# A graph-network layer on one core: another start-up order, and output banks that two engines fill with the bias

## The chip, the cores and the metric

One core of a Trainium2 chip runs the whole layer. The metric is device time in microseconds for one execution. Engines: TensorE (PE; its weight loads are PEld), VectorE (DVE), ScalarE (ACT), GpSimd (POOL) and the DMA queues of SP, ACT and POOL.

## The reference

```
h   = relu(layernorm(x))                       # x: 100000 x 128
z   = relu(concat(h[src], edge_attr) @ msg_w1 + msg_b1)    # 25000 edges
agg = segment_sum(z @ msg_w2 + msg_b2, dst)    # dst is sorted
u   = relu(concat(h, agg) @ upd_w1 + upd_b1)
out = x + u @ upd_w2 + upd_b2
```

All in fp32. Only nodes that are some edge's dst have an aggregate; the other rows of `agg` are zero.

## The kernel before

The work runs in G = 49 groups. A group is 2048 consecutive nodes (T = 16 tiles of 128 rows, in four quarters q = 0 to 3) and 512 consecutive edges (C = 4 tiles). The nodes are updated as if they had no edges. The rows of the edges' src and dst nodes are gathered from x (`xs`, `xd`); the messages are summed along the sorted edges by one scan on VectorE (L802), which holds the running sum per dst and starts afresh where the key changes (`mask`); the last edge of each dst then gives the corrected row, and these rows are scattered over the stored ones.

Every engine has its own program, written out by hand for all groups, and they meet at semaphores: an engine works strictly in the order written, so an instruction that waits holds all behind it.

- **GpSimd** issues all indirect transfers: for group g it issues the 4 + 4 gathers of group g+2 (L391), then the 4 scatters of group g-1 (L396), which wait for that group's edge sums (`v_oute`) and for its node rows to be stored (`s_store`).
- **SP** issues loads of x (L242), of edge attributes and the mask, and the stores of results.
- **VectorE**, in `group(i, k)`: statistics of the next group's tiles (L561), first output add (L778), variance (L656 to L665), the scan, the rest of the norm, nine norm tiles (L705) between the output adds, the add for the edge rows (L831). `with_c2` (L233, called from L702) adds the bias upd_b2 to half-quarters of x for quarters 0 and 1, four 256-column adds a group.
- **ScalarE** normalizes the other node tiles and all edge tiles and evacuates PSUM with relu.
- **TensorE** transposes, and multiplies in fp32. `output` (L887) writes u @ U2 for one quarter into one of two banks, `bO[0]` (quarters 0, 2) and `bO[1]` (1, 3). For quarters 2 and 3 and for the edges' bank `bE` it accumulates on a bias that a bf16 matmul of three bias parts (`bias`, L882) has put there.

At the start SP loads the dst keys (`dext`, one row of keys per group) and src, VectorE tests that the keys ascend, and TensorE brings the flag together. Each of SP, GpSimd and VectorE reads the flag and branches: were the edges unsorted, they would sort them first (VectorE counts ranks). In these inputs they are sorted and the branch jumps over that part. Then VectorE builds the index tables (`in_idx` for gathers; `starts`; `out_idx` and `row_idx` for scatters, the latter switched off if a count of edges beyond their group's nodes, `late`, is not zero), the first statistics, the bias parts, and enters the groups. At the end GpSimd scatters the last group's rows, reads the `late` flag and branches over the repair that it would need.

Of the kernel before, what the change touches and what calls it, by code (L numbers as in the profile page):

```python
# [6 lines left out]
def bass_preln_gnn(  # L7
# [58 lines left out]
    NT = T + 2 * C  # L66

# [3 lines left out]
    SW = EDGES // SB  # L71
    FLAT = 4 * SW + (4 + SB) * GE + 2
# [3 lines left out]
    with ctx:  # L76
# [21 lines left out]
        b1, b2, c1 = sb("b1", [D, 1]), sb("b2", [D, 3]), sb("c1", [D, 1])  # L98

        c2 = sb("c2", [3, 2 * D])  # L100
        c2_hi, c2_mid, c2_lo = (sb(n, [3, 2 * D], bf16) for n in ("c2_hi", "c2_mid", "c2_lo"))
        c2_rest, c2_rest2, c2_sum, c2_sum2 = (sb(n, [3, 2 * D]) for n in ("c2_rest", "c2_rest2", "c2_sum", "c2_sum2"))
        c2_parts = sb("c2_parts", [P, 4, D], bf16)
        vb_parts = sb("vb_parts", [P, D], bf16)
        ones_b = sb("ones_b", [P, GE], bf16)
        c2_rows = sb("c2_rows", [P, D])
# [39 lines left out]
        far_flag = sb("far_flag", [G, 1])  # L146

        sf, df, wf = hsT[0:G, :], hdT[0:G, :], zT[0:G, :]
        same_next, bad, first = (uT[n][0:G, :, :].rearrange("g c p -> g (c p)") for n in range(1, Q))
# [3 lines left out]
        starts = sb("starts", [P, G, C])  # L153
        row_idx = sb("row_idx", [P, G, C], i32)
# [9 lines left out]
        bM, bE = ps("bM"), ps("bE")  # L164


        s_x = [sem(f"s_x{s}") for s in range(R)]
        s_ea = [sem(f"s_ea{s}") for s in range(2)]
        s_src = [sem(f"s_src{s}") for s in range(R)]
# [17 lines left out]
        v_c2 = sem("v_c2")  # L187
# [5 lines left out]
        v_init = sem("v_init")  # L193

        r_blk, r_step, r_rank, r_row, r_scat, r_dma = (sem(n) for n in ("r_blk", "r_step", "r_rank", "r_row", "r_scat", "r_dma"))
# [9 lines left out]
        own_b = flat[0:G, base_f + GE:base_f + 2 * GE]  # L205
        part = flat[0:G, base_f + 2 * GE:base_f + 2 * GE + SB * GE].rearrange("p (b c) -> p b c", b=SB)
        rank = flat[0:G, base_f + (2 + SB) * GE:base_f + (3 + SB) * GE].bitcast(i32)
        attr_row = cmp_a[:, 0:DE]

# [8 lines left out]

        def node_rows(t, base):
            return t[bass.ds(base, GN), :].rearrange("(p t) d -> p t d", t=T)  # L220
# [7 lines left out]
        W_LOADS = 14 * 16  # L228

        def plus_c2(eng, t):  # L230

            n = t.shape[1]
            return eng.tensor_tensor(out=t, in0=t, in1=c2_rows[:, :].rearrange("p (a d) -> p a d", a=1).to_broadcast([P, n, D]),  # L233
                                     op=ALU.add)
# [5 lines left out]
        def _(sp):  # L240
# [3 lines left out]
            def load_keys(d):  # L244

                mid = bass.AP(tensor=d.tensor, offset=d.offset + GE - 1, ap=[[GE, LAST - 1], [1, GE + 2]])
                sp.dma_start(dext[1:LAST, :], mid).then_inc(s_dext, 16)
                sp.dma_start(dext[0:1, 1:GE + 2], d[0:GE + 1].rearrange("(a n) -> a n", a=1)).then_inc(s_dext, 16)
                sp.dma_start(dext[LAST:G, 0:GE + 1], d[EDGE_LAST - 1:EDGES].rearrange("(a n) -> a n", a=1)).then_inc(s_dext, 16)
# [4 lines left out]

            sp.wait_ge(s_fill, 2)
            load_keys(dst)
            load_src(src)
            load_x(0, 0)
# [3 lines left out]
            with sp.If(unsorted != 0):  # L262
                for b in range(SB):
                    if b:
                        sp.wait_ge(r_step, 4 * GE * b)
                    sp.dma_start(dst_blk, dst[b * SW:(b + 1) * SW].partition_broadcast(G)).then_inc(r_blk, 16)
# [15 lines left out]
                sp.wait_ge(s_dext, 96)  # L282
                sp.wait_ge(s_srow, 64)
            sp.wait_ge(s_dext, 48)
            sp.wait_ge(s_srow, 32)
            sp.sem_inc(s_sorted_keys, 1)
            load_x(GN, 1)
            load_x(2 * GN, 2)
# [4 lines left out]

            def load_edges(g, base, s):
                m = mask_dram[bass.ds(g, 1), :].rearrange("a n -> (a n)")
                sp.dma_start(mask[s][:, :], m.partition_broadcast(P)).then_inc(s_ea[s], 16)
                with sp.If(unsorted != 0):
                    sp.dma_start(ea[s][:, :, :], attr_rows(attr_sorted, base)).then_inc(s_ea[s], 16)
                with sp.If(unsorted == 0):
                    sp.dma_start(ea[s][:, :, :], attr_rows(edge_attr, base)).then_inc(s_ea[s], 16)  # L300

            load_edges(0, 0, 0)
            load_edges(1, GE, 1)

# [5 lines left out]
            def step(i, k):  # L310
# [8 lines left out]
                if not static or g + 2 <= LAST:  # L319
                    sp.wait_ge(p_ea, g + 1)  # L320
                    sp.wait_ge(v_run, g + 1)
                    load_edges(g + 2, EDGE_LAST if static and g + 2 == LAST else (g + 2) * GE, k % 2)
# [28 lines left out]
        def _(pool):  # L351
# [6 lines left out]
            pool.iota(gidx[:, :], pattern=[[0, 1]], base=0, channel_multiplier=1).then_inc(s_iota, 1)  # L358
            pool.memset(ident[:, :], 0.0).then_inc(s_ident, 1)
# [5 lines left out]

            pool.wait_ge(s_flag, 1)
            unsorted = pool.value_load(flags[0:1, 0:1])
            with pool.If(unsorted != 0):
                pool.iota(pos_blk, pattern=[[1, SW]], base=0, channel_multiplier=0,
                          allow_small_or_imprecise_dtypes=True).then_inc(r_iota, 1)  # L370
                pool.iota(own, pattern=[[1, GE]], base=0, channel_multiplier=0,
                          allow_small_or_imprecise_dtypes=True).then_inc(r_iota, 1)
                pool.wait_ge(r_rank, 1)
                pool.wait_ge(s_srow, 32)
                with pool.Fori(0, GE) as c:
# [11 lines left out]
                    carry_wait(1)  # L387

# [10 lines left out]
            pool.wait_ge(s_idx, 2)  # L399
            for g in range(AHEAD):  # L400
                gather(0, xs[g % R], g)
                gather(1, xd[g % R], g)
            pool.wait_ge(s_idx, 5)

            for g in range(G):
                n, old = g + AHEAD, g + AHEAD - R
                if n < G:
# [6 lines left out]
                    gather(1, xd[n % R], n)  # L414
                if g > 0:
# [3 lines left out]
            pool.wait_ge(v_oute, G)  # L419
            pool.wait_ge(s_store[LAST % R], 16 * (LAST // R + Q))  # L420
            for k in range(R):
                pool.wait_ge(s_scat[k], 16 * C * (LAST // R))
            scatter(LAST, out_idx)
            for k in range(R):
                pool.wait_ge(s_scat[k], 16 * C * (LAST // R + (k == 0)))

            pool.wait_ge(s_flag, 2)
            late = pool.value_load(flags[0:1, 1:2])
            with pool.If(late != 0):
                for k in range(R):  # L430
                    pool.wait_ge(s_keep[k], 16 * (LAST // R))
                with pool.Fori(0, LAST) as g:
                    pool.tensor_copy(o_idx[:, :], out_idx[:, g, :]).then_inc(s_oi, 1)
                    pool.dma_start(xd[0][:, :, :], erow_dram[bass.ds(g * GE, GE), :].rearrange("(p c) d -> p c d", c=C)).then_inc(s_back, 16)
# [3 lines left out]
                    for c in range(C):  # L438
                        pool.indirect_dma_start(out, bass.IndirectOffsetOnAxis(o_idx[:, c:c + 1], 0), xd[0][:, c, :], None,
                                                bounds_check=NODES - 1, oob_is_err=False).then_inc(s_late, 16)  # L440
                    pool.wait_ge(s_late, 16 * C * (g + 1))
                    carry_wait(1)


        @block.scalar
        def _(act):
# [22 lines left out]
            act.wait_ge(s_dext, 48)  # L469
            act.wait_ge(v_init, 4)  # L470
            for t, v in ((W2[:, :], msg_w2), (U1b[:, :], upd_w1[D:2 * D, :]), (b2[:, 0:1], col(msg_b2)), (b2[:, 1:2], col(msg_b2)),
                         (b2[:, 2:3], col(msg_b2)), (b1[:, :], col(msg_b1)), (c1[:, :], col(upd_b1)),
                         (W1a[:, :], msg_w1[0:D, :]), (W1b[0][0:DE, :], msg_w1[D:D + DE, :]), (W1b[1][DE:P, :], msg_w1[D:D + DE, :]),
                         (U1a[:, :], upd_w1[0:D, :]), (U2[:, :], upd_w2),
                         (c2[:, 0:D], upd_b2.partition_broadcast(3)), (c2_rows[:, :], upd_b2.partition_broadcast(P))):
# [6 lines left out]
            root(0, slice(0, T))  # L482
# [4 lines left out]
            nc.scalar.activation(c2[:, D:2 * D], bE[0:3, D:2 * D], ACT.Copy).then_inc(s_v, 1)  # L487
            act.wait_ge(s_v, 2)
            act.wait_ge(s_w, W_LOADS)

            act.wait_ge(p_hT, 1)
            relu_scaled(hT[0][:, :], bT[0][:, :]).then_inc(a_hT, 1)
            act.wait_ge(s_ln, LN)
            norm_tiles(0, 0, range(TV, T - 4))
            root(1, slice(T, NT))
            act.wait_ge(s_ln, 2 * LN)
            norm_edges(0, 0, range(NE))
# [6 lines left out]
            def group(i, k):  # L504
# [5 lines left out]
                nc.scalar.activation(eaT[:, :], bM[:, 0:2 * P], ACT.Copy).then_inc(a_ea, 1)  # L510
                act.wait_ge(p_hs, g + 1)
# [3 lines left out]
                relu_scaled(hT[0][:, :], bT[1][:, :]).then_inc(a_hT, 1)  # L515
                norm_edges(s, k % R, range(NE, 2 * C))
# [7 lines left out]
                norm_tiles(s, k % R, range(T - 2, T - 1))  # L524
                if more:
# [23 lines left out]
        def _(dve):  # L549
            nc.vector.memset(run[1][:, :], 0.0).then_inc(v_init, 1)  # L550
            nc.vector.memset(ones_b[:, :], 1.0).then_inc(v_init, 1)
            for h in range(2):
                nc.vector.memset(W1b[h][:, :], 0.0).then_inc(v_init, 1)
            nc.vector.memset(c2_parts[:, :, :], 0.0).then_inc(v_init, 1)
            nc.vector.memset(vb_parts[:, :], 0.0).then_inc(v_init, 1)
# [10 lines left out]
            dve.wait_ge(s_dext, 48)  # L566
# [8 lines left out]
            dve.wait_ge(s_flag, 1)  # L575
            unsorted = dve.value_load(flags[0:1, 0:1])
            with dve.If(unsorted != 0):
                dve.wait_ge(r_iota, 2)
                dve.wait_ge(s_iota, 1)
                nc.vector.tensor_copy(df[:, :], d_cur).then_inc(r_dma, 1)  # L580

# [407 lines left out]
```

## Time and profile before

| | |
|---|---|
| median of 3 runs | 812.94 us (811.4 to 816.03) |
| profiled execution | 812.64 us, of it 811.0 us span |
| granted TensorE clock, mean | 0.987 |
| busy: PE, DVE, ACT, POOL | 749.1 (92%), 717.1 (88%), 637.6 (79%), 588.1 us (73%) |
| HBM traffic | 206 GB/s over the span |

The span is what the profiler saw from the first to the last instruction; the time has 1.6 us more. Busy shares are averages over the span, so they say which engine is loaded, not which one ends a wait.

### The profile page before, as it was taken

What the parts mean: (1) busy time and instruction counts of PE and PEld (TensorE: products, weight loads), DVE (VectorE), ACT (ScalarE), POOL (GpSimd) and SP (SyncE); (2) the same over time, 40 slices, a digit from 0 to 9 for tenths busy, and PEclk for the clock granted to TensorE, in tenths of its full rate; (3) what the DMA queues carried; (4) which work ended last, traced back from release to release, by engine and by line L of the source; (5) the groups of instructions that cost most, each with busy time, mean ns of one, the idle gap of its engine ahead of it and who ended that gap; (6) DMA issues with size and microseconds to landing.
All of it is one profiled execution on the core that took longest, in us unless ns stands there. A gap on an engine that the chain in (4) does not pass through costs nothing.

```text
span 811.0 us, 15723 instructions
## 1 busy us (share of the span) xinstructions
PE 749.1 (92%) x4288; PEld 554.1 (68%) x4337; DVE 717.1 (88%) x2745; ACT 637.6 (79%) x1426; POOL 588.1 (73%) x598
## 2 busy tenths in 40 slices
PE   1399999999999999999999999999999999999991
PEld 1277777777777777777777777766776677677761
DVE  4699999999999999999999899998898989899861
ACT  0388888888888888888888888887888778788870
POOL 1777777777777777777777777777777777777742
PEclk9899999999999999999999999999999999999996
DMA  5436567566566576566566567566656665665521
GB/s 194 130 117 221 180 231 231 191 236 235 187 240 237 187 247 230 191 240 240 192 237 235 184 242 234 192 223 229 211 181 242 231 193 210 230 228 181 191 105 55
DMA packets 75207, 166.01 MB, mean 205 GB/s; under 512 B 39361, under 2 KB 46796, under 8 KB 62708
## 3 DMA queue, kind: packets, MB, share of 16 engines
q1 hardware_dynamic: 54558, 128.46, 44.9%
q0 software_dynamic: 18816, 36.12, 15.1%
q8 instruction: 35, 0.57, 0.3%
q10 hardware_dynamic: 1750, 0.46, 0.2%
q14 instruction: 48, 0.39, 0.2%
HBM read 90.58 MB, written 76.86 MB: 206 GB/s over the span
## 4 chain that ended last, share of the span: by engine, by line
POOL 48%; issue 25%; PE 17%; DMA 4%; DVE 4%; POOLq 0%; ACT 0%; DVEq 0%; SPq 0%
POOL out_dram L396 18%; POOL xs L391 15%; POOL xd L391 15%; PE bO L887 4%; PE bP L875 4%; PE bT L866 3%; DMA xd<-in_x_dram,in_idx 1%; PE bM L931 1%; PE bE L887 1%; PE bP L917 1%; DVE st L561 1%; PE bM L933 1%; PE bP L920 1%; DMA out_dram<-xd,row_idx 1%; DMA out_dram<-xin 1%
## 5 line engine op out<-in xcount | busy, mean ns | idle before, releaser
L391 POOL DMA_INDIRECT xs<-in_x_dram,in_idx x196 | 192.9, 984 | 74.5 <-issue 58.8
L396 POOL DMA_INDIRECT out_dram<-xd,row_idx x192 | 193.3, 1007 | 70.8 <-issue 58.0
L391 POOL DMA_INDIRECT xd<-in_x_dram,in_idx x196 | 196.9, 1005 | 61.0 <-issue 57.9
L887 PEld LDWEIGHTS bO<-U,uT 128*128 128x128 f32 x1568 | 198.1, 192 | 25.4 <-issue 23.4
L887 PE MATMUL bO<-U,uT 128*128 128x128 f32 x1568 | 206.9, 275 | 0.0
L875 PE MATMUL bP<-hT,U1a 128*128 128x512 f32 x392 | 202.7, 599 | 0.0
L453 ACT ACTIVATE y<-xin,shift,rstd 128x128 f32<-128x128 f32 x343 | 158.4, 491 | 0.0
L561 DVE BATCH_NORM_STATS2 st<-xin 128x6 f32<-128x128 f32 x784 | 155.6, 271 | 0.0
L501 ACT ACTIVATE uT<-bP,c 128x512 f32<-128x512 f32 x196 | 133.2, 680 | 20.0 <-PE bP L875 20.0
L778 DVE TENSOR_TENSOR xin<-bO,xin 128x512 f32<-128x512 f32 x196 | 133.4, 680 | 12.4 <-PE bO L887 10.6
L705 DVE TENSOR_SCALAR y<-xin,mean,rstd 128x128 f32<-128x128 f32 x441 | 135.7, 359 | 5.5 <-DVE rstd L684 0.5
L866 PE MATMUL bT<-ident,y 128*128 128x128 f32 x784 | 120.2, 276 | 14.2 <-ACT y L453 13.1
L866 PEld LDWEIGHTS bT<-ident,y 128*128 128x128 f32 x784 | 92.8, 142 | 47.0 <-ACT y L453 38.0
L448 ACT ACTIVATE hT<-bT 128x512 f32<-128x512 f32 x196 | 115.0, 587 | 4.7 <-PE bT L866 4.6
L875 PEld LDWEIGHTS bP<-hT,U1a 128*128 128x128 f32 x392 | 68.3, 191 | 52.8 <-issue 51.9
L464 ACT ACTIVATE ys<-xs,shift,rstd 128x128 f32<-128x128 f32 x196 | 80.8, 483 | 21.7 <-DVE shift L695 21.7
L464 ACT ACTIVATE yd<-xd,shift,rstd 128x128 f32<-128x128 f32 x196 | 85.6, 490 | 0.0
L233 DVE TENSOR_TENSOR xin<-xin,c_rows 128x256 f32<-128x256 f32 x196 | 80.4, 411 | 0.0
L802 DVE TENSOR_TENSOR_SCAN run<-mask,run,bM 128x512 f32<-128x512 bf16 x49 | 62.7, 1280 | 12.5 <-PE bM L933 12.4
L561 DVE BATCH_NORM_STATS2 st<-xs 128x6 f32<-128x128 f32 x196 | 42.1, 274 | 30.1 <-DMA xd<-in_x_dram,in_idx 30.1
L480 ACT ACTIVATE st_root<-st_v 128x24 f32<-128x24 f32 (+2 forms) x50 | 11.1, 222 | 70.7 <-DVE st_v L665 70.7
L887 PEld LDWEIGHTS bE<-U,ueT 128*128 128x128 f32 x392 | 51.5, 192 | 1.8
(106 smaller groups left out, 926.9 us busy)
## 6 DMA issues: line engine op xcount, KB each, us to landing
xin<-in_x_dram SPq DMA_DIRECT2D x49, 1024.0 KB
out_dram<-xin SPq DMA_DIRECT2D x48, 1024.0 KB, 4.1
erow_dram<-xd SPq DMA_DIRECT2D x48, 256.0 KB, 4.4
mask<-mask_dram SPq DMA_DIRECT2D x49, 128.0 KB
ea<-in_edge_attr_dram SPq DMA_DIRECT2D x49, 128.0 KB
xs<-in_x_dram,in_idx POOLq DMA_INDIRECT x196
xd<-in_x_dram,in_idx POOLq DMA_INDIRECT x196
out_dram<-xd,row_idx POOLq DMA_INDIRECT x192
```

The source lines that it names most:

```text
L391: pool.indirect_dma_start(t[:, c, :], None, x, bass.IndirectOffsetOnAxis(in_idx[:, g, n, c:c + 1], 0)).then_inc(s_src[g % R], 16)
L396: pool.indirect_dma_start(out, bass.IndirectOffsetOnAxis(table[:, g, c:c + 1], 0), xd[g % R][:, c, :], None, bounds_check=NODES - 1, oob_i ...
L448: return nc.scalar.activation(o, i, ACT.Relu, scale=SQD)
L453: last = nc.scalar.activation(y[s][:, j, :], xin[r][:, j, :], ACT.Identity, scale=rstd[s][:, j:j + 1], bias=shift[s][:, j:j + 1])
L464: last = nc.scalar.activation(tile[s][:, k, :], t[:, k, :], ACT.Identity, scale=rstd[s][:, T + j:T + j + 1], bias=shift[s][:, T + j:T + j ...
L501: nc.scalar.activation(uT[k][:, :, :].rearrange("d c p -> d (c p)"), bP[0][:, :], ACT.Relu, bias=c1[:, 0:1]).then_inc(a_u, 1)
L561: last = nc.vector.bn_stats(st[:, j, :], t[:, k, :])
L705: return V_.tensor_scalar(y[s][:, k, :], xin[r][:, k, :], mean[s][:, k:k + 1], rstd[s][:, k:k + 1], ALU.subtract, ALU.mult)
L778: V_.tensor_tensor(out=o, in0=bO[q % 2][:, :], in1=o, op=ALU.add).then_inc(v_out, 1)
L866: last = nc.tensor.transpose(bank[:, k * P:(k + 1) * P], t, ident[:, :])
L875: mm(bP[0][:, :], U1a[:, :], h[:, :], start=True, stop=True).then_inc(p_pre, 1)
L887: last = mm(bank[:, c * D:(c + 1) * D], u[:, c, :], U2[:, :], start=not biased, stop=not biased or c == 3)
```

## The change

Output banks: `with_c2` is dropped. Instead the whole bank is filled with the bias before TensorE accumulates: VectorE fills `bO[0]` for quarter 2, `bO[1]` for quarter 3 and `bO[0]` for the next group's quarter 0; ScalarE fills `bO[1]` for quarter 1. In group 0 quarters 0 and 1 and in every group the edges' bank still get the bias matmul.

Start: two short loads bring the src and dst indices of the first two groups; they are cast, transposed and copied into `first_idx`, and GpSimd gathers those groups before the sortedness flag. VectorE has no branch any more (GpSimd would count the ranks). ScalarE's queue loads x of group 0 first and then the weights; ScalarE builds `in_idx`. The big key load is cut in two. Statistics of the src rows go with those of the nodes, those of the dst rows come after. The edge attributes are loaded ahead of x for groups 1 and 2, the mask by itself. The rows and tables for the scatters are built inside groups 0 and 1 (`end_rows`, `scatter_tables`). The three bias parts lie on partitions 0, 32 and 64.

End: the `late` flag is read in group 1, and the branch stands ahead of the last scatter.

```diff
 # VectorE
-            def with_c2(g, r, piece):
-                dve.wait_ge(s_y, (Q - 1) * g + piece // 2 + 1)
-                dve.wait_ge(s_w, W_LOADS)
-                plus_c2(nc.vector, xin[r][:, 2 * piece:2 * piece + 2, :]).then_inc(v_c2, 1)
+            def seed(g, q):
+                dve.wait_ge(v_out, Q * g + q - 1)
+                V_.tensor_copy(quad_of(bO[q % 2]), c2_quad).then_inc(v_seed, 1)
...
                 add_out(g, k % R, 0)
                 if more:
                     ln_variance(g + 2, 1 - s)
+                seed(g, 2)
                 dve.wait_ge(p_m, g + 1)
...
                 add_out(g, k % R, 1)
+                seed(g, 3)
+                if g == 0:
+                    end_rows()
+                if g == 1:
+                    scatter_tables()
                 if more:
                     norm(g + 1, (k + 1) % R, 1)
-                    with_c2(g + 1, (k + 1) % R, 0)
                     norm(g + 1, (k + 1) % R, 2)
-                    with_c2(g + 1, (k + 1) % R, 1)
                 add_out(g, k % R, 2)
-                if more:
-                    with_c2(g + 1, (k + 1) % R, 2)
...
                 if more:
-                    with_c2(g + 1, (k + 1) % R, 3)
                     add_out(g, k % R, 3)
+                    seed(g, 4)
 # ScalarE
                 norm_tiles(s, k % R, range(T - 2, T - 1))
+                if g > 0:
+                    act.wait_ge(v_out, Q * g)
+                    nc.scalar.activation(quad_of(bO[1]), c2_quad, ACT.Copy).then_inc(a_seed, 1)
                 if more:
                     root(g + 2)
 # TensorE
-                wait(pe, v_out, Q * g)
-                output(bO[0], uT[0], False).then_inc(p_out, 1)
+                if g == 0:
+                    bias(bO[0], g)
+                    bias(bO[1], g)
+                wait(pe, v_seed, 3 * g)
+                output(bO[0], uT[0], g > 0).then_inc(p_out, 1)
...
+                if g == 1:
+                    pe.wait_ge(v_oute, 1)
+                    pe.wait_ge(s_idf, 1)
+                    index_columns(wf, bE).then_inc(s_idx_ps, 1)
+                    pe.wait_ge(s_bad, 2)
+                    mm(late_ps, ones[0:G, :], bad_sum[:, 1:2], start=True, stop=True).then_inc(s_late_ps, 1)
...
-                output(bO[1], uT[1], False).then_inc(p_out, 1)
-                pe.wait_ge(v_out, Q * g + 1)
-                bias(bO[0], g)
+                wait(pe, a_seed, g)
+                output(bO[1], uT[1], g > 0).then_inc(p_out, 1)
+                pe.wait_ge(v_seed, 3 * g + 1)
...
                 def update_edges():
                     wait(pe, v_oute, g)
+                    if g == 0:
+                        pe.wait_ge(s_starts, 1)
+                    if g == 1:
+                        pe.wait_ge(s_idx, 2)
+                        pe.wait_ge(s_late_flag, 1)
                     bias(bE, g)
...
-                pe.wait_ge(v_out, Q * g + 2)
-                bias(bO[1], g)
+                pe.wait_ge(v_seed, 3 * g + 2)
                 pe.wait_ge(a_u, Q * g + 4)
 # SP, first of all
+            for n, d in enumerate((src, dst)):
+                sp.dma_start(raw[n * AHEAD * C:(n + 1) * AHEAD * C, :],
+                             d[0:AHEAD * GE].rearrange("(m p) -> m p", p=P)).then_inc(s_raw, 16)
 # GpSimd
+            pool.wait_ge(s_first, 1)
+            first_gather(0, xs[0], 0, s_xs0)
+            first_gather(1, xd[0], 0, s_src[0])
+            first_gather(0, xs[1], 1, s_src[1])
+            first_gather(1, xd[1], 1, s_src[1])
             pool.wait_ge(s_flag, 1)
             unsorted = pool.value_load(flags[0:1, 0:1])
...
-            pool.wait_ge(s_idx, 2)
-            for g in range(AHEAD):
-                gather(0, xs[g % R], g)
-                gather(1, xd[g % R], g)
-            pool.wait_ge(s_idx, 5)
+            pool.wait_ge(s_in_idx, 2)
...
+                if g == 1:
+                    pool.wait_ge(s_idx, 2)
+                    pool.wait_ge(s_late_flag, 1)
+                    late = pool.value_load(flags[0:1, 1:2])
                 if g > 0:
                     pool.wait_ge(v_oute, g)
```

## Rows read from the trace of the kernel before

**Rows 1.** Stretches: us, then busy PE, PEld, DVE, ACT, POOL, clock, DMA
```profile
75.10:180.00 104.90, 104.53 (x609) 78.12 (x615) 99.64 (x383) 90.05 (x203) 80.08 (x82) 1.00 0.63 215
...
630.00:760.00 130.00, 124.51 (x714) 91.53 (x720) 118.11 (x456) 106.20 (x238) 99.83 (x100) 1.00 0.64 210
```

**Rows 2.** Timeline of VectorE: start us, length us, instruction [idle before]
```profile
48.35 1.27 DVE L802 TENSOR_TENSOR_SCAN run<-mask,run,bM 128x512 f32<-128x512 bf16 x1
...
61.83 0.69 DVE L778 TENSOR_TENSOR xin<-bO,xin 128x512 f32<-128x512 f32 x1 [0.38 <-PE bO L887]
...
63.57 1.28 DVE L802 TENSOR_TENSOR_SCAN run<-mask,run,bM 128x512 f32<-128x512 bf16 x1 [0.41 <-PE bM L933]
...
67.00 0.68 DVE L778 TENSOR_TENSOR xin<-bO,xin 128x512 f32<-128x512 f32 x1
...
425.74 1.28 DVE L802 TENSOR_TENSOR_SCAN run<-mask,run,bM 128x512 f32<-128x512 bf16 x1 [0.41 <-PE bM L933]
...
788.28 1.28 DVE L802 TENSOR_TENSOR_SCAN run<-mask,run,bM 128x512 f32<-128x512 bf16 x1 [1.24 <-PE bM L933]
```

**Rows 3.** Timeline of GpSimd: first gathers of groups 0, 4, 48; first scatter
```profile
17.04 1.73 POOL L391 DMA_INDIRECT xs<-in_x_dram,in_idx  x1 [15.13 <-DVE in_idx L622]
...
61.75 1.02 POOL L396 DMA_INDIRECT out_dram<-xd,row_idx  x1 [2.85 <-DMA out_dram<-xin]
...
66.95 0.99 POOL L391 DMA_INDIRECT xs<-in_x_dram,in_idx  x1 [0.30 <-issue]
...
755.72 0.99 POOL L391 DMA_INDIRECT xs<-in_x_dram,in_idx  x1 [0.31 <-issue]
```

**Rows 4.** Timeline from 414 to 418 us, GpSimd and VectorE
```profile
414.46 0.94 POOL L391 DMA_INDIRECT xd<-in_x_dram,in_idx  x1 [0.31 <-DMA out_dram<-xd,row_idx]
414.69 1.11 DVE L705 TENSOR_SCALAR y<-xin,mean,rstd 128x128 f32<-128x128 f32 x4
...
415.71 1.23 POOL L391 DMA_INDIRECT xd<-in_x_dram,in_idx  x1 [0.30 <-issue]
415.71 0.41 DVE L233 TENSOR_TENSOR xin<-xin,c_rows 128x256 f32<-128x256 f32 x1
...
416.64 0.68 DVE L778 TENSOR_TENSOR xin<-bO,xin 128x512 f32<-128x512 f32 x1
...
417.24 0.41 DVE L233 TENSOR_TENSOR xin<-xin,c_rows 128x256 f32<-128x256 f32 x1
...
417.24 1.23 POOL L391 DMA_INDIRECT xd<-in_x_dram,in_idx  x1 [0.30 <-issue]
```

**Rows 5.** Timeline of ScalarE, one group
```profile
410.63 0.22 ACT L480 ACTIVATE st_root<-st_v 128x24 f32<-128x24 f32 x1 [1.06 <-DVE st_v L665]
...
412.57 0.72 ACT L532 ACTIVATE ueT<-run,c 128x512 f32<-128x512 f32 x1
```

**Rows 6.** Chain that ended last, up to 50 us: start us, us, what
```profile
1.76 6.12 DMA flat<-in_dst_dram
...
10.49 3.46 issue
...
26.56 6.66 DMA xd<-in_x_dram,in_idx
...
37.03 0.29 DVE c_hi L745
...
41.21 1.34 DVE xin L233 x4
```

**Rows 7.** The same chain from 755 us on
```profile
765.27 4.98 DMA xd<-in_x_dram,in_idx
...
775.39 0.22 PE bO L882
...
794.30 2.04 DMA out_dram<-xin
```

**Rows 8.** Instructions of line 429: count, length ns, first and last start
```profile
L429 POOLq COMPARE_BRANCH  x1: 45/45/45, 803.6 to 803.6; - x1
```

More of the change, by code:

```diff
@@ L145, in bass_preln_gnn @@
         lastg = sb("lastg", [G, 1])
-        far_flag = sb("far_flag", [G, 1])
-        sf, df, wf = hsT[0:G, :], hdT[0:G, :], zT[0:G, :]
-        same_next, bad, first = (uT[n][0:G, :, :].rearrange("g c p -> g (c p)") for n in range(1, Q))
+        base_row, consts = sb("base_row", [G, 1]), sb("consts", [G, 5])
+        dkey = hdT[0:G, :]
+        raw = run[0][0:FIRST, 0:P].bitcast(i32)
+        rawf = run[0][0:FIRST, P:2 * P]
         bad_sum = sb("bad_sum", [G, 2])
@@ L208, in bass_preln_gnn @@
         attr_row = cmp_a[:, 0:DE]
+        sf, df, wf, same_next, bad, first = (part[:, n, :] for n in range(6))
         def wait(eng, s, count):
@@ L226, in col, with quad_of @@
             return v.rearrange("(n a) -> n a", a=1)
[L228 to L234, printed above, removed]
+        WV_LOADS, W_LOADS = 5 * 16, 8 * 16
+        c2_quad = c2_rows.rearrange("p (a d) -> p a d", a=1).to_broadcast([P, 4, D])
+        def quad_of(bank):
+            return bank[:, :].rearrange("p (a d) -> p a d", a=4)
         block = ctx.enter_context(nc.Block())
@@ L292, in _ @@
             sp.wait_ge(s_mstore, 16)
[L294 to L303, printed above, removed]
+            load_mask(0, 0)
+            load_mask(1, 1)
             def keep_rows(g, s):
@@ new lines, in _ @@
+                for b in range(1, SB):
+                    pool.wait_ge(r_dma, b + 2)
+                    pool.tensor_tensor(out=part[:, 0, :], in0=part[:, 0, :], in1=part[:, b, :], op=ALU.add).then_inc(r_dma, 1)
+                for n, op in ((2, ALU.mult), (3, ALU.add)):
+                    pool.wait_ge(r_dma, SB + n)
+                    pool.tensor_tensor(out=part[:, 0, :], in0=part[:, 0, :], in1=consts[:, n:n + 1].to_broadcast([G, GE]), op=op).then_inc(r_dma, 1)
+                pool.wait_ge(r_dma, SB + 4)
@@ L373, in _ @@
+                pool.tensor_copy(rank, part[:, 0, :]).then_inc(r_rank, 1)
                 pool.wait_ge(r_rank, 1)
@@ L454, in norm_tiles @@
                                                 scale=rstd[s][:, j:j + 1], bias=shift[s][:, j:j + 1])
+                    if first and j == TV - 1:
+                        last.then_inc(s_y, 1)
                     if j == 3 * T // 4 - 1:
@@ new lines, in _ @@
+            V_.tensor_tensor(out=mrow[:, :], in0=d_cur, in1=d_prev, op=ALU.is_equal).then_inc(s_mrow, 1)
+            dve.wait_ge(s_firsts_ps, 1)
+            V_.tensor_copy(starts[:, :, :].rearrange("p g c -> p c g"),
+                           bE[:, 0:C * G].rearrange("p (c g) -> p c g", c=C)).then_inc(s_starts, 1)
+            dve.wait_ge(s_src[0], landed(0))
+            dst_tiles = slice(T + C, NT)
+            stats(0, range(T + C, NT)).then_inc(s_tiles_stats, 1)
+            ln_variance(1, 0, dst_tiles)
@@ L757, in _ @@
-            dve.wait_ge(s_c2, 6)
-            V_.scalar_tensor_tensor(out=c2_sum2[:, :], in0=c2_mid[:, :], scalar=ident[0:3, 1:2], in1=c2_sum[:, :],
-                                    op0=ALU.mult, op1=ALU.add).then_inc(s_c2, 1)
-            dve.wait_ge(s_c2, 7)
-            dve.wait_ge(v_init, 6)
-            for n in range(5):
-                t, half = (vb_parts[0:3, :], slice(D, 2 * D)) if n == 4 else (c2_parts[0:3, n, :], slice(0, D))
-                last = V_.scalar_tensor_tensor(out=t, in0=c2_lo[:, half], scalar=ident[0:3, 2:3],
-                                               in1=c2_sum2[:, half], op0=ALU.mult, op1=ALU.add)
@@ L766, in _, with end_rows @@
-            last.then_inc(s_c2, 1)
-            for piece in range(2 * QV):
-                with_c2(0, 0, piece)
+            V_.tensor_copy(bias_parts[64:65, :], c2_rest2[64:65, :]).then_inc(s_c2, 1)
+            def end_rows():
+                V_.tensor_tensor(out=same_next, in0=d_cur, in1=d_next, op=ALU.is_equal).then_inc(s_idc, 1)
+                V_.tensor_scalar(bound[:, :], gidx[:, :], float(GN), float(GN), ALU.mult, ALU.add).then_inc(s_idc, 1)
+                V_.tensor_scalar(lastg[:, :], gidx[:, :], float(LAST), float(FAR), ALU.is_equal, ALU.mult).then_inc(s_idc, 1)
+                dve.wait_ge(s_idc, 4)
+                V_.tensor_scalar(bound[:, :], bound[:, :], float(NODE_LAST), lastg[:, 0:1], ALU.min, ALU.add).then_inc(s_idc, 1)
+                dve.wait_ge(s_ends, 2)
+                V_.scalar_tensor_tensor(out=wf, in0=same_next, scalar=float(FAR), in1=df,
+                                        op0=ALU.mult, op1=ALU.add).then_inc(s_idf, 1)
+                dve.wait_ge(s_idc, 5)
+                V_.tensor_scalar(bad, df, bound[:, 0:1], None, ALU.is_ge).then_inc(s_idc, 1)
+                dve.wait_ge(s_idc, 6)
+                V_.reduce_sum(bad_sum[:, 1:2], bad, axis=AX.X).then_inc(s_bad, 1)
@@ L861, in _, with index_columns @@
             mm(bE[:, 0:D], W2T[:, :], U1b[:, :], start=True, stop=True)
-            mm(bE[0:3, D:2 * D], b2[:, :], U1b[:, :], start=True, stop=True).then_inc(s_v_ps, 1)
+            mm(bE[0:NB, D:2 * D], b2[:, :], U1b[:, :], start=True, stop=True).then_inc(s_v_ps, 1)
+            def index_columns(t, bank):
+                for c in range(C):
+                    last = nc.tensor.transpose(bank[:, c * G:(c + 1) * G], t[:, c * P:(c + 1) * P], ident[0:G, 0:G])
+                return last
             def transposed(bank, tiles):
```

386 lines of the change are left out of this document (218 added, 168 removed).

## The prediction

> **What bounds the kernel now.** I read the page's busy shares first: TensorE 92%, VectorE 88%, GpSimd 73% (the table of the profile before). They mislead, because they average two regimes. The table by stretches separates them: from 75 to 180 us TensorE is busy 104.53 of 104.90 us, from 630 to 760 us only 124.51 of 130 [rows 1]. So I took a clock that ticks once a group, the scan at L802, from VectorE's timeline [rows 2]. Group 1's scan starts at 63.57, group 25's at 425.74: 24 periods of 15.09 us. From there to group 48's at 788.28 there are 23 periods of 15.76 us. In the first regime VectorE waits for TensorE twice a group, 0.38 us before the first output add and 0.41 us before the scan; TensorE sets the pace.
>
> The second regime is GpSimd's. Its timeline [rows 3] has the first gather of group 4 at 66.95 and of group 48 at 755.72: 44 periods of 15.65 us, from the beginning. GpSimd issues 12 indirect transfers a group, and is slower than TensorE all along; gathers run ahead, so compute notices only after some twenty groups, and then inherits the pace. Its busy share hides this: between two transfers lie 0.30 us that no view counts as busy [rows 4].
>
> Why 15.65? An undisturbed gather takes 0.94 us and the next starts 1.25 us after it [rows 4]; four scatters take 66.95 - 61.75 = 5.20 us [rows 3]. The floor is 8 x 1.25 + 5.20 = 15.20 us. The missing 0.45 us shows in the same stretch: two gathers take 1.23 us, and each starts within 0.01 us of a `with_c2` add (L233), a VectorE instruction with two SBUF inputs [rows 4]. The gather at 414.46 has four norm tiles (L705) running over it and still takes 0.94.
>
> **The change, part by part.** *Output banks.* Four `with_c2` adds a group go. Together they take 1.34 us, 0.335 each [rows 6]. Three VectorE copies (`seed`) come, 512 columns from SBUF into PSUM, a form that the trace lacks. Nearest is the output add, same width, reading PSUM: 0.60 us from start to next start, 0.68 us long [rows 4]. Bounds: 0.335 (a `with_c2` slot) and 0.9 (half as much again as the add, since nothing shows what writing a bank costs); I take 0.60, for the width is the same. Two of the three follow the add whose bank they refill and wait for its end, 0.08 us each. VectorE's sum is 15.09 - 0.38 - 0.41 + 3 x 0.60 + 2 x 0.08 - 1.34 = 14.9 us a group.
>
> TensorE loses two bias matmuls, 0.22 us each in the chain [rows 7]: 15.09 - 0.44 = 14.65. ScalarE gains one 512-column copy. Nearest is its 512-column pass from SBUF, 0.72 us [rows 5]. It lands just before the square root, where ScalarE stands idle 1.06 us [rows 5], so I cost it at nothing; uncovered it would be 0.7 us on an engine with slack.
>
> Queued behind the new waits: behind `seed(g,2)`, the scan (0.41 us of its slot was idle, so it is some 0.2 us later); behind TensorE's wait for `seed(g,3)`, the last output tile.
>
> GpSimd: if L233 is what stretches it, its period falls from 15.65 towards the 15.20 floor. I take 15.30, leaving 0.1 for the norm tiles, which could still touch it. This is then the largest of the three sums, so GpSimd keeps setting the pace.
>
> *The start.* Today the first gather waits for keys (landed at 7.88), the sortedness test, VectorE's branch (3.46 us) and index tables, and starts at 17.04; the eighth starts at 26.56 and lands 6.66 us later [rows 3, 6]. After: two short index lists go out first on SP, at about 1.0. Landing: 2.0 us for a small store at the quiet end [rows 7], 6.1 for the slow key load [rows 6]; I take 2.5 (16 short rows), then 0.7 for cast, transpose and copy. First gather at 4.2 (to 8). The eighth is 9.5 us later, at 13.7, the sixteenth at 23.7. Landing takes 5.0 to 6.7 us [rows 6, 7]: 19.5 and 29.5.
>
> VectorE: from the landing to the bias split took 3.8 us (33.22 to 37.03), the split 4.2 [rows 6]. With half the tiles and fewer split steps I estimate 3.3 and 2.8: 25.6. Then the pieces from 42.55 (the end of the adds at 41.21 [rows 6]) to the scan at 48.35 [rows 2], 5.8, plus a seed 0.6: 32.0; by the landing at 29.5, with eight statistics, add, variance and seed behind it, 33.0. I take **scan 0 at 33** (29 to 38) against 48.35.
>
> The moved repair tables are given back in groups 0 and 1. Four passes of 512 columns at 0.60 and three tiny ones, 2.7 us, in group 0; some 1.5 us in group 1. Scan 1 comes at 33.0 + 14.9 + 2.7 = 50.6. The tables are ready 6.2 us after it: 3.4 to the second add (63.57 to 67.00 [rows 2]), 0.7 add, 0.6 seed, 1.5 tables. At 56.8, plus 0.5, my allowance for reading the flag, GpSimd may begin the first scatter: **57.3 against 61.75** [rows 3]. It has the 32 gathers done by then: sixteen by 25, a flag read and a branch (3.5 us, as on VectorE), sixteen more by 49. So of 13 us won by early gathers GpSimd keeps 4.45; TensorE's bias for the edges waits some 1 to 2 us once, for the tables share its bank.
>
> SP's queue gains two index loads, one more key load and three weight loads, all issued before the flag is known, when SP has nothing else to do. The mask goes last in the start: its source row is written at about 20, and a store and a load at up to 5 us each [rows 7] end by 30, under scan 0.
>
> *The end.* The branch moves in front of the last scatter. It ends at 803.6 [rows 8], and the span at 811.0, so it and the flag read are worth 0.4 us; the 7 us after it stay, as far as I can see.
>
> **Sum.** Group 4's gathers land at 57.3 + 5.2 + 10.2 + 5 = 77.7. Compute wants them 4 us before scan 3 (50.6 + 2 x 14.9 + 1.5 = 81.9), at 77.9. GpSimd thus paces from group 4 on. Group 48's first gather: 755.72 - 4.45 - 44 x (15.65 - 15.30) = 735.9, 19.8 us earlier; the tail behind it is as before, less 0.4. Span 811.0 - 20.2 = 790.8. The profiled execution took 812.64 for its 811.0, beside a median of 812.94. So 792.4, plus about half a microsecond for TensorE's one wait: **793**. At the floor of 15.20 it is 4.4 less; the doubt in scan 0 is 4 to 5 either way.
>
> **Rivals.** *Nothing is freed on GpSimd.* The seeds stretch the gathers as the adds did, or the norm tiles are the cause. Then 15.65 stays, and only 4.45 + 0.4 us are won: 808. For it: stretched transfers often have a norm tile near. Against: 414.46 beside 415.71 [rows 4], and a seed has one SBUF input. The Trainium skill, SBUF — State Buffer, section Who interferes with whom, speaks for this rival: descriptor writing is blocked by Vector instructions in the two-port modes, as `tensor_scalar` between SBUF tiles can be, whereas its probe did not see `tensor_tensor` stall a DMA. By that rule the norm tiles hold GpSimd, L233 does not, and 808 results. The trace disagrees: 1.23 us over L233, 0.94 under four norm tiles.
>
> *Compute paces at 15.5.* VectorE, at 14.9 with hardly any idle time, picks up waits (p_m, the second bank) of 0.6 us a group. Scan 2 at 50.6 + 14.9 + 1.5 = 67.0, scan 48 at 67.0 + 46 x 15.5 = 780, 8.3 earlier: 804.
>
> *Slower.* One place: the seeds' slot on VectorE. Scan 48 is no earlier than 788.28 when the pace is (788.3 - 67.0)/46 = 15.7, that is when a seed takes 0.87 us in place of 0.60. At 0.97 us each, pace 16.0, scan 48 comes at 803: 827.
>
> *The start brings nothing to GpSimd.* The tables come as late as today's first scatter (61.75), but the adds' hold is gone: 812.6 - 15.4 - 0.4 = 797.
>
> **Chances.** Forecast 0.58; late tables (797) 0.12; compute at 15.5 (804) 0.10; nothing freed (808) 0.13; slower (827) 0.07. The range 784 to 808 goes from floor and early start to the edge of the third. A change of 0.5%, 4.1 us, is about what a measurement of this kernel can tell from none: under 808.6 are the first three and half of the fourth, so faster 0.87, within 0.07, slower 0.06.
>
> **What would show it.** No gather near 1.23 us over a VectorE add; group-to-group distance of first gathers near 15.3 with none of them idle; first gather near 4, first scatter near 57 with GpSimd waiting for the tables before it; seeds 0.6 to 0.7 us long; from the middle on VectorE's statistics waiting for gathers. Wrong if GpSimd waits for stores or edge sums in the middle (compute paces), if seeds are near 0.9, or if gathers stay stretched.

## The result and the profile after

The changed kernel takes 804.83 us (median of 4, 799.38 to 805.36), the kernel before beside it 813.12: ratio 0.9887, 95% interval 0.9861 to 0.9913. It is 8.3 us faster. The forecast was 793, a gain of 20; the time lies in the forecast range, the gain is 8.3 of the 20 us. The profiled execution took 805.23 us for a span of 803.4.

GpSimd, first from its timeline and then from the chain that ended last:

```profile
7.46 1.23 POOL L403 DMA_INDIRECT xs<-in_x_dram,first_idx  x1 [5.47 <-DVE first_idx L680]
...
26.55 0.94 POOL L403 DMA_INDIRECT xd<-in_x_dram,first_idx  x1 [0.30 <-issue]
...
46.71 0.94 POOL L499 DMA_INDIRECT xd<-in_x_dram,in_idx  x1 [0.30 <-issue]
63.83 1.02 POOL L504 DMA_INDIRECT out_dram<-xd,row_idx  x1 [16.18 <-issue]
...
69.04 0.99 POOL L499 DMA_INDIRECT xs<-in_x_dram,in_idx  x1 [0.30 <-issue]
...
746.57 1.19 POOL L499 DMA_INDIRECT xs<-in_x_dram,in_idx  x1 [0.30 <-issue]
```

```profile
POOL 56%; issue 30%; PE 6%; DVE 3%; DMA 3%; POOLq 0%; ACT 0%; SPq 0%; DVEq 0%
...
1.34 4.33 DMA run<-in_dst_dram
...
26.55 7.66 DMA xd<-in_x_dram,first_idx
...
755.68 6.96 DMA xd<-in_x_dram,in_idx
```

Set against [rows 3]: the first gather moved from 17.04 to 7.46, but the first scatter from 61.75 to 63.83. Between the 32nd gather and it GpSimd stands still for 16.18 us. The view names no releaser for it ("issue"); what ended shortly before, at 62.55, is VectorE's last table, below. Group 4's first gather, the tick from which GpSimd paces, moved from 66.95 to 69.04. From there to group 48's are 44 periods of 15.40 us, against 15.65 before. GpSimd's busy time over these 44 groups, before and after (span, then busy and number of transfers):

```profile
66.95:755.72 688.77, 526.53 (x528) 1.00 0.65 218
69.04:746.57 677.53, 515.06 (x528) 1.00 0.65 220
```

The transfers got 11.5 us shorter; what lies between them is 162 us both times. So the shorter period is all in the length of the transfers. The chain's first row points to the same engine: POOL and "issue", which is mostly the gaps between its transfers, make up 86% of the span.

VectorE's timeline of the start:

```profile
17.93 0.88 DVE L687 BATCH_NORM_STATS2 st<-xs 128x6 f32<-128x128 f32 x4 [5.37 <-DMA xs<-in_x_dram,first_idx]
...
37.04 0.69 DVE L754 COPY bO<-c 128x512 f32<-128x512 f32 x1
37.63 1.27 DVE L875 TENSOR_TENSOR_SCAN run<-mask,run,bM 128x512 f32<-128x512 bf16 x1
...
42.30 0.67 DVE L820 TENSOR_TENSOR flat<-flat 49x512 f32<-49x512 int32 x1
...
54.43 0.69 DVE L850 TENSOR_TENSOR xin<-bO,xin 128x512 f32<-128x512 f32 x1 [1.06 <-PE bO L962]
...
56.28 1.27 DVE L875 TENSOR_TENSOR_SCAN run<-mask,run,bM 128x512 f32<-128x512 bf16 x1
...
61.39 0.50 DVE L835 CAST out_idx<-bE 128x196 int32<-128x196 f32 x1
...
61.99 0.56 DVE L841 TENSOR_SCALAR row_idx<-bE,skip 128x196 int32<-128x196 f32 x1
```

Scan 0 is 10.7 us earlier than in [rows 2]; the tables that the first scatter needs (L835, L841) stand behind scan 1 and end at 62.55. At 17.93 VectorE had waited 5.37 us for the first gathered rows. A seed is 0.69 us long and the scan starts 0.59 after it.

The two stretches of [rows 1], with the same columns:

```profile
75.10:180.00 104.90, 104.25 (x598) 77.36 (x603) 102.75 (x379) 94.36 (x212) 79.94 (x82) 1.00 0.63 216
630.00:760.00 130.00, 126.81 (x724) 93.57 (x731) 124.14 (x457) 114.73 (x257) 98.87 (x102) 1.00 0.63 214
```

VectorE (third) and ScalarE (fourth) are busier than before, by 3 and 4 us in the first stretch, TensorE as busy (104.25 against 104.53 us); none of that lengthened the group.

One stretch, VectorE then GpSimd, to be laid beside [rows 4]:

```profile
200.56 0.68 DVE L754 COPY bO<-c 128x512 f32<-128x512 f32 x1
200.70 0.94 POOL L499 DMA_INDIRECT xd<-in_x_dram,in_idx  x1 [0.30 <-issue]
```

A seed that is running when the gather starts leaves it at 0.94 us; the `with_c2` add that runs when the gather at 417.24 starts made it 1.23.

### The profile page after: what moved, and what is told of

The parts are those of the page before. It is cut to its first block, busy times and chain, and to the rows that moved or that the text cites. A ratio compares the mean times of both kernels' runs of the same rounds, so it can differ in the third digit from the quotient of the medians.

```text
span 803.4 us, 15333 instructions
## 1 busy us (share of the span) xinstructions
PE 745.4 (93%) x4193; PEld 548.1 (68%) x4242; DVE 733.7 (91%) x2687; ACT 665.3 (83%) x1480; POOL 574.6 (72%) x599
## 4 chain that ended last, share of the span: by engine, by line
POOL 56%; issue 30%; PE 6%; DVE 3%; DMA 3%; POOLq 0%; ACT 0%; SPq 0%; DVEq 0%
POOL out_dram L504 21%; POOL xs L499 18%; POOL xd L499 16%; PE bO L962 2%; PE bP L949 1%; PE bT L940 1%; POOL xs L403 1%; DMA xd<-in_x_dram,first_idx 1%; DMA xd<-in_x_dram,in_idx 1%; POOL xd L403 1%; DMA run<-in_dst_dram 1%; DVE xin L850 0%; DVE y L757 0%; POOLq L504 0%; DVE st L687 0%
## 5 line engine op out<-in xcount | busy, mean ns | idle before, releaser
L504 POOL DMA_INDIRECT out_dram<-xd,row_idx x192 | 191.1, 995 | 86.2 <-issue 74.0
L499 POOL DMA_INDIRECT xs<-in_x_dram,in_idx x188 | 183.1, 974 | 57.3 <-issue 56.4
L499 POOL DMA_INDIRECT xd<-in_x_dram,in_idx x188 | 179.9, 957 | 58.9 <-issue 56.1
L962 PEld LDWEIGHTS bO<-U,uT 128*128 128x128 f32 x1568 | 196.1, 193 | 27.9 <-issue 27.4
L962 PE MATMUL bO<-U,uT 128*128 128x128 f32 x1568 | 210.7, 278 | 0.9
L949 PE MATMUL bP<-hT,U1a 128*128 128x512 f32 x392 | 206.4, 608 | 0.9
L757 DVE TENSOR_SCALAR y<-xin,mean,rstd 128x128 f32<-128x128 f32 x440 | 129.2, 356 | 5.9 <-DVE rstd L737 0.9
L940 PEld LDWEIGHTS bT<-ident,y 128*128 128x128 f32 x784 | 90.9, 142 | 60.3 <-ACT y L559 37.8
L949 PEld LDWEIGHTS bP<-hT,U1a 128*128 128x128 f32 x392 | 67.6, 193 | 53.7 <-issue 53.1
L754 DVE COPY bO<-c 128x512 f32<-128x512 f32 x146 | 101.1, 692 | 1.7
L1016 PE MATMUL bM<-zT,V 128*128 128x512 f32 x98 | 50.0, 592 | 2.6
```

What stands on the lines that cost most here:

```text
L499: pool.indirect_dma_start(t[:, c, :], None, x, bass.IndirectOffsetOnAxis(in_idx[:, g, n, c:c + 1], 0)).then_inc(s_src[g % R], 16)
L504: pool.indirect_dma_start(out, bass.IndirectOffsetOnAxis(table[:, g, c:c + 1], 0), xd[g % R][:, c, :], None, bounds_check=NODES - 1, oob_i ...
L757: return V_.tensor_scalar(y[s][:, k, :], xin[r][:, k, :], mean[s][:, k:k + 1], rstd[s][:, k:k + 1], ALU.subtract, ALU.mult)
L940: last = nc.tensor.transpose(bank[:, k * P:(k + 1) * P], t, ident[:, :])
L949: mm(bP[0][:, :], U1a[:, :], h[:, :], start=True, stop=True).then_inc(p_pre, 1)
L962: last = mm(bank[:, c * D:(c + 1) * D], u[:, c, :], U2[:, :], start=False, stop=c == 3, skip_group_check=seeded)
```

## The experiments

Every run's span is split at two ticks of GpSimd's timeline, the first gathers of groups 4 and 48 (all in us; the time is the median, the span that of the profiled execution, which for "banks only" was its slowest):

| kernel | first scatter | group 4 | 44 periods of | group 48 to end | span | time |
|---|---|---|---|---|---|---|
| before | 61.75 | 66.95 | 15.65 | 55.3 | 811.0 | 813.1 |
| after | 63.83 | 69.04 | 15.40 | 56.8 | 803.4 | 804.8 |
| banks only | 63.39 | 68.59 | 15.41 | 57.9 | 804.7 | 802.3 |
| ends only | 62.13 | 67.77 | 15.83 | 52.9 | 817.3 | 815.6 |
| two inputs | 64.63 | 69.83 | 15.75 | 53.1 | 815.9 | 816.6 |
| early tables | 50.74 | 55.94 | 15.43 | 53.1 | 787.8 | 789.1 |
| three scatters | 62.89 | 66.80 | 14.78 | 62.0 | 778.9 | 780.8 |
| copy for add | 61.43 | 66.63 | 15.48 | 54.5 | 802.1 | 803.2 |

**The two halves apart.** The kernel before with the banks of the change, and the kernel after with the banks of before.

All lines of the seeds, the adds and the bias matmuls go one way or the other; of each kernel the first:

```diff
 # banks only, against the kernel before
-                    with_c2(g + 1, (k + 1) % R, 0)
...
+                seed(g, 2)
...
 # ends only, against the kernel after
-                seed(g, 2)
...
+                    with_c2(g + 1, (k + 1) % R, 0)
...
```

> The kernel before with the output banks alone changed: no two-input adds on VectorE, three VectorE copies and one ScalarE copy a group instead; start and end as before. Theory (the banks bring the whole gain, by freeing GpSimd; the rebuilt ends cost a little): first gather of group 4 near 66.9 as before, GpSimd's period 15.40 in place of 15.65, so 812.6 - 44 x 0.256 = about 801.5, that is faster than the kernel after (804.8). Rival (the ends bring the gain): about 813, period 15.65.

Measured: 802.33 us, ratio to before 0.9856 (0.98 to 0.9911).

```profile
63.39 1.02 POOL L401 DMA_INDIRECT out_dram<-xd,row_idx  x1 [4.99 <-DMA out_dram<-xin]
...
68.59 1.07 POOL L396 DMA_INDIRECT xs<-in_x_dram,in_idx  x1 [0.30 <-issue]
...
746.85 1.19 POOL L396 DMA_INDIRECT xs<-in_x_dram,in_idx  x1 [0.30 <-issue]
```

With the start of before the first scatter waits for the store of group 0, not for tables. The period (15.41) is as expected; the first gather of group 4 comes 1.7 us later than the 66.9 expected, and why is open.

> The kernel after with the output banks alone undone: the four two-input adds and the bias matmuls are back, the rebuilt start and end stay. Theory: GpSimd's period returns to 15.65 and the first scatter stays near 64, waiting for its tables, so 804.8 + 11.3 = about 816, slower than before by 3. Rival (the gathers are stretched by the norm tiles, and the gain comes from the ends): the period stays near 15.4 and the time near 805.

Measured: 815.59 us, ratio 1.0036 (1.001 to 1.0063).

```profile
169.79 1.21 POOL L499 DMA_INDIRECT xd<-in_x_dram,in_idx  x1 [0.30 <-issue]
...
169.77 0.41 DVE L753 TENSOR_TENSOR xin<-xin,c 128x256 f32<-128x256 f32 x1
```

The stretched gathers are back: of the 26 at whose start such an add was running, all took 1.0 us or more (here 1.21). The time is as expected, though its parts are not: the period is 15.83, not 15.65, the first scatter comes at 62.13, not near 64, and the tail is 2.3 us shorter than before; the profiled execution was also 3.7 us above the median. The two halves add up: banks -10.8 us (95% interval -16 to -7), ends +2.5 (+0.8 to +5.1), together -8.3, which is what the change measures; that it fits so closely is in part luck, given these intervals. The rival that the ends bring the gain has fallen.

**What holds a gather.** Each VectorE seed becomes an add of the bias and a tile of zeros:

```diff
-                V_.tensor_copy(quad_of(bO[q % 2]), c2_quad).then_inc(v_seed, 1)
+                V_.tensor_tensor(out=quad_of(bO[q % 2]), in0=c2_quad, in1=none_quad, op=ALU.add).then_inc(v_seed, 1)
```

> The kernel after, with each of the three VectorE copies into an output bank replaced by an add of the same bias and a tile of zeros, so two SBUF inputs in place of one, same 512 columns, same place in the program. Theory (it is an add with two SBUF inputs that holds a gather's issue): the adds take as long as the copies, 0.69 us, 2.1 us a group against 1.6 for the four adds of the kernel before, so gathers near 1.2 to 1.6 us come back over them and the period rises to 15.65 to 15.8: 816 to 823. Rival (number of SBUF inputs makes no difference, or the output must also be in SBUF): no gather stretched over them, period 15.40, 805.

Measured: 816.58 us, ratio to before 1.004 (1.0016 to 1.0063), so the whole gain is gone and more.

```profile
330.28 1.48 POOL L502 DMA_INDIRECT xd<-in_x_dram,in_idx  x1 [0.30 <-issue]
...
330.27 0.68 DVE L758 TENSOR_TENSOR bO<-c,none 128x512 f32<-128x512 f32 x1
```

Same length, same output bank, running when the gather starts like the seed at 200.56; the second SBUF input makes a gather of 0.94 us one of 1.48. The start is what counts. The same add 0.02 us behind the start of a gather costs nothing:

```profile
92.95 0.94 POOL L502 DMA_INDIRECT xd<-in_x_dram,in_idx  x1 [0.30 <-issue]
92.97 0.71 DVE L758 TENSOR_TENSOR bO<-c,none 128x512 f32<-128x512 f32 x1
```

In this kernel 29 gathers have such an add running at their start, with 0.15 us or more to go: 27 of them took over 1.0 us. Of the 22 where the add starts up to 0.19 us after the gather, none did.

The converse, in the kernel before: the add becomes a copy of the tile onto itself, with one input.

```diff
-            return eng.tensor_tensor(out=t, in0=t, in1=c2_rows[:, :].rearrange("p (a d) -> p a d", a=1).to_broadcast([P, n, D]),
-                                     op=ALU.add)
+            return eng.tensor_copy(t, t)
```

The result then lacks the bias in quarters 0 and 1.

> The kernel before with each two-input add of the bias replaced by a VectorE copy of the same two tiles onto themselves, so one SBUF input, output in SBUF, same 256 columns; the bias of quarters 0 and 1 is left out of the result. Theory (two SBUF inputs are what holds a gather's issue): the gathers over these copies take 0.94 to 1.0 us, the period falls from 15.65 to about 15.4, and the time to about 801 to 802, as with the banks alone. Rival (by the Trainium skill, SBUF - State Buffer, section Who interferes with whom, copies between SBUF tiles can hold descriptor writing and two-input adds were not seen to): the copies stretch the gathers at least as much as the adds did, period 15.65 or more, 813 or more.

Measured: 803.17 us, ratio 0.9872 (0.9834 to 0.991); period 15.48.

```profile
535.74 0.59 DVE L704 TENSOR_SCALAR y<-xin,mean,rstd 128x128 f32<-128x128 f32 x2
536.14 1.21 POOL L390 DMA_INDIRECT xd<-in_x_dram,in_idx  x1 [0.30 <-issue]
...
536.25 0.28 DVE L233 COPY xin<-xin 128x256 f32<-128x256 f32 x1
536.46 0.33 DVE L704 TENSOR_SCALAR y<-xin,mean,rstd 128x128 f32<-128x128 f32 x1
536.71 0.28 DVE L233 COPY xin<-xin 128x256 f32<-128x256 f32 x1
```

The time is as the theory had it, the rows are not quite: a copy inside SBUF holds a gather too. The gather of 1.21 us has a norm tile running at its start and the first copy 0.11 us behind it. The second copy starts 0.57 us behind it; 13 gathers of `xd` under a single copy that starts 0.33 to 0.69 us behind take 0.94 to 0.95, so the 0.27 us are put down to the start. Over all transfers from the first scatter on that share more than 0.03 us with such an instruction, the excess over 0.94 us (gathers) or 0.985 (scatters) is on the mean:

| instruction | kernel | transfers | mean excess, ns |
|---|---|---|---|
| add, two SBUF inputs, into SBUF | before | 126 | 129 |
| add, two SBUF inputs, into PSUM | two inputs | 156 | 123 |
| copy, SBUF to SBUF | copy for add | 116 | 59 |
| copy, SBUF to PSUM | after | 178 | 32 |

These means mix early and late instructions, and what else ran over the same transfers. Cleaner are the gathers at whose start the instruction is running, with 0.15 us or more to go:

| running when the gather starts | kernel | gathers | mean, us | longest, us |
|---|---|---|---|---|
| add, two SBUF inputs, into PSUM (0.68 us) | two inputs | 29 | 1.27 | 1.49 |
| add, two SBUF inputs, into SBUF (0.41 us) | before | 24 | 1.14 | 1.49 |
| copy, SBUF to SBUF (0.28 us) | copy for add | 11 | 1.04 | 1.08 |
| norm tile | after | 56 | 0.98 | 1.07 |
| output add, one input PSUM, one SBUF (0.68 us) | after | 70 | 0.96 | 0.99 |
| copy, SBUF to PSUM (0.69 us) | after | 36 | 0.95 | 0.97 |

The output add is a TENSOR_TENSOR too, so it is the second SBUF input that holds, and not the operation. The rule "two inputs hold, one does not" is too simple all the same, for the copy inside SBUF holds; "the copies hold at least as much" is wrong for the time, and with 0.28 against 0.41 us the copy is also the shorter instruction.

**The tables early.** `end_rows` and `scatter_tables` move into VectorE's wait for the first gathered rows; TensorE transposes into banks that nobody uses yet.

```diff
             V_.tensor_tensor(out=first, in0=d_cur, in1=d_prev, op=ALU.not_equal).then_inc(s_firsts, 1)
+            end_rows()
+            scatter_tables()
             dve.wait_ge(s_gathered, 1)
...
-                if g == 0:
-                    end_rows()
-                if g == 1:
-                    scatter_tables()
 # TensorE, ahead of the groups; the pieces in group 1 go
+            pe.wait_ge(s_idf, 1)
+            index_columns(wf, bP[1]).then_inc(s_idx_ps, 1)
+            pe.wait_ge(s_bad, 2)
+            mm(late_ps, ones[0:G, :], bad_sum[:, 1:2], start=True, stop=True).then_inc(s_late_ps, 1)
```

> The kernel after, with the rows and tables for the scatters built before group 0, in the 5.4 us in which VectorE waits for the first gathered rows; TensorE transposes them into banks that nobody uses yet. Theory (GpSimd paces from its first scatter on, and that scatter waits for tables that the change put behind scan 1): the first scatter then waits for the store of group 0 only, issued near 46 and landed near 52, in place of 63.83; every later tick comes 11 to 12 us earlier, so about 793 to 794. Rival (compute or another wait takes its place at once, for instance the scatters of group 1): under 3 us gained, 802 to 805.

Measured: 789.13 us, ratio to before 0.9711 (0.9664 to 0.9757): 15.7 us under the kernel after, and the fastest of those that do the whole computation. VectorE, then GpSimd:

```profile
17.08 0.56 DVE L791 TENSOR_SCALAR row_idx<-bP,skip 128x196 int32<-128x196 f32 x1
18.75 0.87 DVE L687 BATCH_NORM_STATS2 st<-xs 128x6 f32<-128x128 f32 x4 [1.11 <-DMA xs<-in_x_dram,first_idx]
```

```profile
50.74 1.02 POOL L504 DMA_INDIRECT out_dram<-xd,row_idx  x1 [1.49 <-DMA out_dram<-xin]
...
55.94 0.99 POOL L499 DMA_INDIRECT xs<-in_x_dram,in_idx  x1 [0.30 <-issue]
...
734.72 0.99 POOL L499 DMA_INDIRECT xs<-in_x_dram,in_idx  x1 [0.30 <-issue]
```

The tables are done at 17.6 and cost nothing: VectorE still waits 1.11 us for the rows behind them. The first scatter now waits for the store of group 0, 13.1 us earlier than after. That is 1 to 2 us more than expected, and the time is 4 us under the 793 to 794 expected. The 13.1 us carry through to group 48 (746.57 to 734.72, less 1.3 for a period of 15.43); the rest of the 15.7, 3.8 us, lies in the tail.

**Is GpSimd the bound?** Three of the four scatters of each group are issued.

```diff
             def scatter(g, table):
-                for c in range(C):
+                for c in range(3):
```

> The kernel after with GpSimd issuing three of the four scatters of each group; a quarter of the corrected rows is left out of the result. Nothing else changes. Theory (GpSimd is the bound of the kernel after from its first scatter on): its floor falls by one scatter, 1.30 us, from 15.40 to 14.1 a group, under the 14.9 of the computing engines, which then set the pace: scan 1 near 56.3, the next near 73, then 46 periods of 14.9 to 758, and 21.4 to the end: 779, with the 1.8 outside the span 781. Rival (the computing engines themselves pace at 15.4 with their waits, and GpSimd follows): the period stays near 15.4 and the time near 805.

Measured: 780.75 us, ratio 0.961 (0.9576 to 0.9644). The chain of this kernel, its first row:

```profile
PE 90%; DVE 3%; POOL 2%; DMA 2%; issue 2%; SPq 0%; POOLq 0%; DVEq 0%
```

Without 1.3 us of GpSimd's 15.4 the chain goes over from GpSimd to TensorE, and the scans come every 14.9 us. So it is GpSimd that holds the kernel after at 15.40. (Its mean of 14.78 in the table is that of GpSimd catching up, at 14.0 a group, and then following.)

## Why the prediction was right in the mechanism and wrong in the size

- **GpSimd paces, the adds stretch it: right.** Five runs agree: add the second input and the period rises to 15.75, take the adds out and it falls to 15.41 and 15.48, put them back and it rises to 15.83, take a scatter out and the chain leaves GpSimd. The rival "nothing is freed on GpSimd" gave 808 with a period of 15.65 and has fallen. The Trainium skill, SBUF — State Buffer, section Who interferes with whom, has copies between SBUF tiles among those that can lock GpSimd out, and says that an instruction with two SBUF inputs contends with a GpSimd instruction that reads SBUF. Both agree with the rows here (1.04 and 1.14 to 1.27 us on the mean, in place of 0.94). What differs is the probe that it reports, on which alone the forecast had drawn, and in which two-input instructions did not stall transfers: here they cost most.
- **One of its rows did not show what it was read for.** "The gather at 414.46 has four norm tiles (L705) running over it and still takes 0.94." They start 0.23 us behind the gather, and there the adds cost next to nothing either: 43 gathers of the kernel before with a `with_c2` add 0.19 to 0.6 us behind their start take 0.95 us on the mean. At 415.71 a norm tile was still running when the stretched gather started. Only the gather at 417.24 has the add without a norm tile. Norm tiles are not innocent: in the kernel before, 23 gathers had a `with_c2` add that started up to 0.19 us behind them, and the 20 of these that took 1.23 to 1.40 us are the 20 with a norm tile running at their start. That the gain comes from the adds is shown by the runs without them, not by [rows 4].
- **Size of that term: 11.2 us, not 15.4.** The period came out at 15.40 instead of 15.30: 4.2 us less than forecast over 44 periods. The stretching was not all gone: in these groups 31 transfers are still over 0.07 us too long, 4.3 us together (62 and 15.7 us before), mostly under norm tiles and the small variance instructions. That is 0.10 us a group, as much as was allowed for it. The other 0.1 is the floor: 15.20 was put together from single rows, but the shortest of the 44 groups took 15.25 us.
- **The start: the step that failed.** "At 56.8, plus 0.5 ... GpSimd may begin the first scatter: 57.3 against 61.75." It began at 63.83: +2.1 us instead of -4.45, 6.5 us off. Term by term: the short lists landed at 5.67 instead of 3.5, and from there to the first gather it took 1.8 us instead of 0.7 (7.46 against 4.2); the sixteenth gather was issued at 26.55 against 23.7 and landed after 7.66 us, not 5.8 (34.23 against 29.5); from there scan 0 took 3.4 us, as forecast, so 37.63 against 33.0. To scan 1 it took 18.65 against 17.6, VectorE waiting 1.06 us for TensorE at 54.43. From scan 1 to the tables' end 6.27 against 6.2. From the tables to the scatter it took 1.28 us against the 0.5 allowed: the load of the flag takes 0.31, and 0.91 us lie between the last release and the first scatter also in the kernel before and in early tables, where no flag is read behind the wait. The forecast had nothing for that. 4.6 + 1.05 + 0.1 + 0.8 = 6.5. The forecast had the order of the waits right, and the rival nearest to what happened, late tables, had 12 in 100. With the tables early the start is worth 11.0 us to GpSimd (66.95 to 55.94): the first gathers were not useless, what they won was spent on tables put behind two scans.
- **The end: its own term too small, the tail longer.** From scan 48 to the end of the span it takes 21.4 us in all runs with the new end that kept four scatters, 22.7 with the old one: worth 1.3 us, not 0.4. The flag's read and branch are 0.35 of it, as forecast; the rest is GpSimd's DRAIN at the end of its program, 6.92 us in the three runs with the old end and 5.95 in these. The forecast had that part unchanged; why it is shorter is open. But from group 48's first gather to scan 48 it took 35.4 us against 32.6 before. Banks only has 35.2 there with the old end and early tables 31.7 with the new one, so the new end is not what lengthened it. The last gathers landed after 6.96 us against 4.98 [rows 7] (6.98 in banks only), and the chain shows what followed: TensorE had stood idle for 3.08 us, and its granted clock over the next 2 us (766 to 768) is 0.58, so mostly the lower level of 1.2 GHz. Eight output matmuls took 1.71 us there and 0.89 at full clock; the three pieces of the chain that ran at the low clock took some 1.6 us more than their like. Why the gathers landed late is open.
- **The time fits a rival by chance.** "Compute paces at 15.5" gave 804, with 10 in 100. In its sum VectorE's own waits put the scans 15.5 apart; here they are 14.9 apart wherever nothing is waited for, and with one scatter less on GpSimd they keep to 14.9.
- **Right:** a seed's slot of 0.60 us (0.59), VectorE's sum of 14.9 us (the scans are 14.9 apart wherever nothing is waited for), ScalarE's copy at nothing on the path.

The misses of start, period and tail (56.8 against a forecast 55.3 - 0.4) are 6.5 + 4.2 + 1.9 = 12.6 us; the span missed its forecast by 803.4 - 790.8 = 12.6. All three went the same way, the start is the largest.

## What to carry to other kernels

Find the engine that paces and the instruction from which it paces; an earlier start counts only as far as it moves that instruction, and work that is moved out of the start must not land in front of it. Here 4 us of table building placed behind two scans cost more than all early gathers won, and the same work in a wait of 5.4 us cost nothing. And when a DMA issue on GpSimd is longer in some places than in others, look at which VectorE instruction is running when it starts: whether it has a second SBUF input or copies inside SBUF decides whether it holds the transfer at all, its remaining length for how long.

## What the runs showed of the hardware that was not expected

- A VectorE add with two SBUF inputs that is running when an indirect gather starts makes its issue longer: a 0.41 us add started with it made it 1.23 in place of 0.94, a 0.68 us add 1.48, though that one writes PSUM; started 0.23 us earlier, the longer add made it 1.28. A copy of the same 512 columns from SBUF to PSUM and an add with one input in PSUM leave it at 0.94 to 0.99.
- Such an add that started up to 0.19 us behind the gather cost nothing in all 22 cases of "two inputs", where no norm tile ran at the gather's start. In the kernel before, with a norm tile running there, all 20 gathers took 1.23 to 1.40 us; why the two together hold is open.
- Norm tiles over a gather may add nothing [rows 4] or a little: the mean excess under them in the kernel after is 21 ns over 151 transfers.
- The second of the two short index loads, 8 rows of 512 bytes and 1.34 us after the start, took 4.33 us to land, over twice the 2.04 us of the store at the quiet end [rows 7].
